# A tile's mask added by a DMA in the sixteen-head attention, and the last two blocks' keys made from old keys

## The edit

It makes MADE 10 in place of 11. Tile 15 of a head, in heads 1 to 15, is now Lt: a first ScalarE pass writes `relu(g c - 1)`, a DMA issued by GpSimd adds `(adj - 1) * 2^112` to it from DRAM, and a second pass takes `relu(. + 1)`. The array in DRAM is written once, in the first head. In layer 1 the keys of blocks 14 and 15 are the nucleus times the keys of step one (turned to rows in round 14), scaled and turned back, and the work of TensorE and ScalarE at the end of step one is put in another order. Logits of g = T are made and their maximum is taken in two parts. What is left out below is renamed buffers, semaphores, and weights moved in the arena to make room.

```diff
@@ -266,15 +267,19 @@
     tile_of = lambda n: n // 2 * 3 + n % 2
-    MADE = T - GROUPS
+    MADE = T - GROUPS - 1
+    LAST = T - 1
     slot_of = lambda n, par: (n + 1 - par) % 2
+    made_slot = lambda n: n % 2
     Gs = core.take(2 * T, m.w + nb * BANK).rearrange("p (u t) -> p u t", u=2)
+    Lt = core.take(N) if shared else None
     spans = [slice(c * TC, (c + 1) * TC) for c in range(QUARTERS)]
...
@@ -315,6 +322,9 @@
                 sp.dma_start(cb[:, u, :], c_dram[u, :].partition_broadcast(P)).then_inc(c_in[u], 16)
+            if shared:
+                sp.wait_ge(far_ready, 1)
+                sp.dma_start(far_dram, Lt[:, :]).then_inc(far_stored, 16)
             with sp.Fori(1, H // 2) as p:
...
@@ -362,12 +372,16 @@
                     v = slot_of(k, par)
+                    if k == 1:
+                        pool.wait_ge(last_passes, h * 2 - 1)
                     pool.wait_ge(max_done, h * GROUPS + (k + 1 - GROUPS))
...
                         gather_factors(h + 1, 1 - par)
+                    if k == 1:
+                        pool.dma_start(Lt[:, :], far_dram, accum_op=ALU.add).then_inc(last_masked, 16)
...
@@ -432,8 +446,15 @@
                         relu_half(n, 1)
+                        if n == 1:
+                            act.wait_ge(mm_done, h * T + 2)
+                            nc.scalar.activation(Lt[:, :], cb[:, par], ACT.Relu, bias=-1.0, scale=Gs[:, par, LAST:LAST + 1]) \
+                                .then_inc(last_passes, 1)
                         if n == 2:
                             move_sums(h - 1, 1 - par)
+                        if n == MADE - 2:
+                            act.wait_ge(last_masked, h * 16)
+                            nc.scalar.activation(Lt[:, :], Lt[:, :], ACT.Relu, bias=1.0).then_inc(last_passes, 1)
                     return
...
@@ -443,6 +464,7 @@
                     act.wait_ge(deg_moved, 1)
+                    act.wait_ge(far_stored, 16)
...
@@ -559,7 +581,7 @@
                         dve.wait_ge(mm_done, h * T + (ahead + 1 + 2))
-                    nc.vector.scalar_tensor_tensor(Pt[:, slot_of(n, par), cols_of(half)], passed(half), 1.0, m.adj[:, jt, cols_of(half)],
+                    nc.vector.scalar_tensor_tensor(Pt[:, made_slot(n), cols_of(half)], passed(half), 1.0, m.adj[:, jt, cols_of(half)],
                                                    ALU.add, ALU.mult).then_inc(prob_done, 1)
...
@@ -589,6 +611,7 @@
                     dve.wait_ge(mm_done, T + 2)
+                    nc.vector.tensor_scalar(Lt[:, :], m.adj[:, LAST], 1.0, FAR, ALU.subtract, ALU.mult).then_inc(far_ready, 1)
...
@@ -679,9 +702,12 @@
                         pe.wait_ge(prob_done, h * T + (jt + 3))
+                    elif jt == LAST:
+                        tile_ = Lt
+                        pe.wait_ge(last_passes, h * 2)
                     elif jt % 3 < 2:
                         n = jt // 3 * 2 + jt % 3
-                        tile_ = Pt[:, slot_of(n, par)]
+                        tile_ = Pt[:, made_slot(n)]
                         pe.wait_ge(prob_done, h * (2 * MADE) + (2 * n + 2 + 2 + T - 2 * MADE))
...
@@ -1313,6 +1339,19 @@
+    old_keys = Es[1].rearrange("p (t a) -> p t a", t=T)
+    key_rows = Es[2][:, 0:2 * 2 * W2N].rearrange("p (u a) -> p u a", u=2)
+    last_AT = Es[3].rearrange("p (t n) -> p t n", t=T)
+    AT_of = lambda g: last_AT if g == END else AT
+    part_max = small[:, 51:52]
+    keys_made, rows_moved = sem("old_keys_and_products"), sem("old_keys_and_products_moved")
+    PART = NG + 3
+    rows_made = lambda g: NG + 1 + 3 * (g - (END - 1))
+    keys_turned = lambda g: rows_made(g) + 1
...
@@ -1366,12 +1405,12 @@
             store_xa(END - 1)
-            store_xa(END)
             load_adj(T)
...
             sp.dma_start(XF[:, :, :], xf_dram.rearrange("t p d -> p t d")).then_inc(f_in, 16)
+            store_xa(END)
             sp.wait_ge(m_done, T)
...
@@ -1428,14 +1467,42 @@
                     pe.wait_ge(e_ready, g)
-                if g == T:
-                    pe.wait_ge(kq_moved, T)
-                    pe.wait_ge(z_moved, END - 1)
+                logits_of(g, range(N // BANK)).then_inc(l_done, 1)
...
+            def logits_of(g, banks):
                 i = g % T
-                for c in range(N // BANK):
+                for c in banks:
                     last = nc.tensor.matmul(core.bank(c), KQ[half_of(g), 1, i * P:(i + 1) * P],
                                             KQ[half_of(g), 0, c * BANK:(c + 1) * BANK], start=True, stop=True)
-                last.then_inc(l_done, 1)
+                return last
...
+            def turn_old_keys(n):
+                pe.wait_ge(e_ready, T)
+                if n >= 2:
+                    pe.wait_ge(rows_moved, n - 1)
+                for c in range(G):
+                    at = (n * G + c) * P
+                    for s_ in range(2):
+                        last = nc.tensor.transpose(core.bank(2 + n % 2)[:, c * P + s_ * W2N:c * P + (s_ + 1) * W2N],
+                                                   KQ[0:64, s_, at:at + P], m.ident[0:64, 0:64])
+                last.then_inc(keys_made, 1)
...
+            def key_products(g):
+                u = g - (END - 1)
+                pe.wait_ge(t_moved, g * NG + NG)
+                pe.wait_ge(rows_moved, NG)
+                if u:
+                    pe.wait_ge(kq_moved, END)
+                accumulate(nc, core.bank(3)[:, u * P:(u + 1) * P], [(AT_of(g)[:, jt], old_keys[:, jt]) for jt in range(T)]) \
+                    .then_inc(keys_made, 1)
...
+            def turn_keys(g):
+                u = g - (END - 1)
+                pe.wait_ge(rows_moved, NG + u + 1)
+                for s_ in range(2):
+                    last = nc.tensor.matmul(core.bank(3)[64:128, 2 * P + s_ * P:2 * P + (s_ + 1) * P],
+                                            key_rows[:, u, s_ * W2N:(s_ + 1) * W2N], m.ident[:, :], start=True, stop=True)
+                last.then_inc(keys_made, 1)
...
@@ -1487,18 +1554,20 @@
-            def a_product(g):
-                pe.wait_ge(t_moved, g * NG + NG)
-                if Begun.products:
-                    pe.wait_ge(xa_ready, Begun.products)
-                if Begun.sums:
-                    pe.wait_ge(z_moved, Begun.sums)
-                for jt in range(T):
+            def a_product(g, first=0, behind=T):
+                if first == 0:
+                    pe.wait_ge(t_moved, g * NG + NG)
+                    if Begun.products:
+                        pe.wait_ge(xa_ready, Begun.products)
+                    if Begun.sums:
+                        pe.wait_ge(z_moved, Begun.sums)
+                for jt in range(first, behind):
                     if g == T and jt % TC == 0:
                         pe.wait_ge(x_in[jt // TC], 16)
-                    last = nc.tensor.matmul(mbank, AT[:, jt], XA[:, jt], start=(jt == 0), stop=(jt == T - 1))
-                last.then_inc(m_done, 1)
-                Begun.products += 1
+                    last = nc.tensor.matmul(mbank, AT_of(g)[:, jt], XA[:, jt], start=(jt == 0), stop=(jt == T - 1))
+                if behind == T:
+                    last.then_inc(m_done, 1)
+                    Begun.products += 1
...
@@ -1544,6 +1613,9 @@
                 r_product(g, 0, 6)
+                if g == END - 1:
+                    turn_old_keys(0)
+                    turn_old_keys(1)
                 if i >= BEHIND:
...
@@ -1552,6 +1624,9 @@
                     post_sum(j)
+                if g == END - 1:
+                    turn_old_keys(2)
+                    turn_old_keys(3)
                 if i >= 1:
...
@@ -1581,28 +1656,34 @@
             post_keys(END - 2)
-            a_product(END - 1)
+            key_products(END - 1)
+            a_product(END - 1, 0, 4)
+            turn_keys(END - 1)
+            a_product(END - 1, 4, 12)
+            pe.wait_ge(z_moved, END - 1)
+            pe.wait_ge(kq_moved, END - 1)
+            logits_of(T, range(3)).then_inc(keys_made, 1)
+            a_product(END - 1, 12)
+            turn(END, (0, 1))
+            r_product(END, 5, 6)
+            turn(END, (2, 3))
+            r_product(END, 6, 7)
+            key_products(END)
+            r_product(END, 7, 8)
+            turn_keys(END)
+            r_product(END, 8, 9)
+            pe.wait_ge(kq_moved, T)
+            logits_of(T, [3]).then_inc(l_done, 1)
+            r_product(END, 9, T)
             post_turn(END - 1, 0)
             post_turn(END - 1, 1)
-            r_product(END, 5, 7)
-            turn(END, (0, 1))
-            r_product(END, 7, 8)
-            turn(END, (2, 3))
-            r_product(END, 8, 9)
-            post_keys(END - 1)
-            a_product(END)
-            r_product(END, 9, 11)
+            logits(T + 1)
+            a_product(END, 0, 8)
+            logits(T + 2)
+            a_product(END, 8)
+            post_sum(END - 1)
             post_turn(END, 0)
-            r_product(END, 11, 12)
-            post_keys(END)
```

(75 more changed lines are left out.)

## What the kernel has to compute

```
# layer 0, 16 heads of 32 columns
scores = leaky_relu(score1[:, :, None] + score2[:, None, :], 0.2) + (1 - adj) * -65500
attn   = softmax(scores);   hidden = attn @ seq            # then W_out, bias, elu
# layer 1, two steps s
for s in range(2):
    logits = (Xa @ W1) @ W2 @ (Xa @ W3).T
    A  = softmax over the nucleus of each row (the fewest largest entries with 0.9 of the weight)
    Xf = R @ Xf;   Xa = A @ Xa;   Z += Xf @ U1[s] + Xa @ U2[s]
```

## The kernel as it stood

| | |
|---|---|
| median of 3 runs | 3438.18 us (3437.71 to 3438.73) |
| the profiled execution | 3433.15 us, span 3431.4 us |
| granted TensorE clock, mean | 0.973 |
| PE busy | 3136.9 us, 91% |
| DVE busy | 2631.3 us, 77% |
| ACT busy | 2129.8 us, 62% |
| POOL busy | 508.6 us, 15% |

### Profiler output for the unedited kernel

One profiled execution on the slowest core, in us unless ns is written; L12 is line 12 of the kernel. 1 busy time (PEld: TensorE's weight loads), 2 busy tenths in 40 slices (PEclk: granted clock), 3 DMA queues, 4 the chain that ended last, 5 costly groups with the idle time before them and its releaser, 6 DMA issues. The chain is left out here.

```text
span 3431.4 us, 38948 instructions
## 1 busy us (share of the span) xinstructions
PE 3136.9 (91%) x14464; PEld 1311.8 (38%) x14520; DVE 2631.3 (77%) x3670; ACT 2129.8 (62%) x2277; POOL 508.6 (15%) x274
## 2 busy tenths in 40 slices
PE   7899999987799999896999999999999998899988
PEld 3322222343344444442444444444444444322223
DVE  4699999788999999959999999762333333488884
ACT  2577777667899999538999998331111112477762
POOL 1166676410000000000000000000000000011100
PEclk9999999997899999997999999999999999999999
DMA  6101000443122222241111111311111115000101
GB/s 165 39 25 37 28 33 37 136 56 104 25 31 34 31 31 31 31 138 40 31 31 31 31 31 31 94 63 37 36 60 46 46 34 104 26 26 25 67 25 49
DMA packets 120452, 169.72 MB, mean 49 GB/s; under 512 B 38697, under 2 KB 72361, under 8 KB 114921
## 3 DMA queue, kind: packets, MB, share of 16 engines
q1 hardware_dynamic: 75776, 130.26, 11.2%
q0 software_dynamic: 44544, 37.75, 8.0%
HBM read 158.10 MB, written 39.26 MB: 58 GB/s over the span
## 5 line engine op out<-in xcount | busy, mean ns | idle before, releaser
L217 PE MATMUL banks<-arena 128*128 128x512 f32 (+4 forms) x2480 | 905.0, 517 | 53.3 <-DVE arena L489 13.5
L691 PE MATMUL banks<-arena 128*32 128x512 f32 x7168 | 809.1, 598 | 57.7 <-DVE arena L562 45.9
L1665 DVE SCALAR_TENSOR_TENSOR arena<-arena 128x2048 bf16<-128x2048 f32 x272 | 641.9, 2360 | 1.1
L217 PEld LDWEIGHTS banks<-arena 128*128 128x128 f32 (+3 forms) x2480 | 397.0, 175 | 510.1 <-issue 465.6
L1789 ACT ACTIVATE arena<-arena 128x2048 uint8<-128x2048 f32 x240 | 480.5, 2002 | 113.2 <-DVE arena L1683 74.5
L1794 ACT ACTIVATE arena<-arena 128x2048 int8<-128x2048 f32 x240 | 479.0, 1996 | 0.0
L1499 PE MATMUL banks<-arena 128*128 128x512 f32 x1024 | 448.5, 596 | 21.8 <-ACT arena L1809 21.8
L691 PEld LDWEIGHTS banks<-arena 128*32 128x32 f32 x7168 | 206.5, 110 | 625.8 <-issue 383.1
L426 ACT ACTIVATE banks<-arena 128x1024 f32<-128x1024 f32 x330 | 369.1, 1119 | 123.4 <-DVE arena L562 119.8
L1450 PE MATMUL banks<-arena 128*128 128x512 bf16 (+1 forms) x1248 | 412.9, 477 | 3.6 <-issue 2.4
L562 DVE SCALAR_TENSOR_TENSOR arena<-banks,arena 128x1024 f32<-128x1024 f32 x330 | 388.1, 1217 | 12.4
(11 more groups left out here) (179 smaller groups left out, 2684.2 us busy)
## 6 DMA issues: line engine op xcount, KB each, us to landing
arena<-adjT POOLq DMA_DIRECT2D x48, 512.0 KB, 14.2
arena<-c SPq DMA_DIRECT2D x24, 1024.0 KB, 4.7
arena<-adjT SPq DMA_DIRECT2D x16, 1024.0 KB, 6.6
arena<-adj SPq DMA_DIRECT2D x16, 1024.0 KB, 5.1
arena<-x SPq DMA_DIRECT2D x12, 1024.0 KB, 9.5
y<-arena POOLq DMA_DIRECT2D x32, 256.0 KB, 4.1
x<-L_beta SPq DMA_DIRECT2D x16, 256.0 KB, 5.5
x<-arena POOLq DMA_DIRECT2D x16, 256.0 KB, 4.1
```

What stands on the lines that cost most here:

```text
L217: last = nc.tensor.matmul(out, lhsT, rhs, start=(n == 0), stop=(n == len(pairs) - 1))
L691: last = nc.tensor.matmul(sums(par, b)[i * Q:(i + 1) * Q, :], Vs[:, par, jt, b * Q:(b + 1) * Q], tile_[:, i * BANK:(i + 1) * BANK], start= ...
L1665: return own.put(nc.vector.scalar_tensor_tensor(masked[:, :], Es[u][:, :], tables[u][:, PLUS, h:h + 1], Es[u][:, :], ALU.is_gt, ALU.mult, ...
```

## On the chip

About level: a run takes 0.32% more time than it did.

The changed kernel takes 3447.56 us (median of 10 runs, 3443.14 to 3452.26) against 3435.69 us for the kernel before on the same chip (10 runs, 3432.41 to 3438.79). The ratio is 1.0032, 95% interval 1.0024 to 1.0040: about 11 us slower. The profiled execution has a span of 3443.8 us, 12.4 us more than before.

What follows compares the result with a forecast made beforehand. VectorE was taken as the limit in fifteen heads, with TensorE busy throughout at the seam. Heads 4 + head 1 6 + seam 4 = +14 us, less a little for estimates made on the dark side: 3449 us, range 3422 to 3470.

Steps and rivals of the forecast that it cites:

- A head would get 0.3 us slower: Attention, fifteen heads: VectorE saves 2.4 us a head but waits 2.7 us for ScalarE's passes, +4 us over all fifteen.
- the two waits behind the first pass: Attention heads: VectorE would wait 1.1 + 0.9 us behind ScalarE's first whole-tile pass of 2.0 us.
- the maximum under which it hides: Attention heads: a ScalarE pass hides only under VectorE's work on other data, a maximum of about 1.2 us.
- Head 1 would start about 6 us late: Passage to head 1: ScalarE waits about 5 us for the 1 MB mask's store, behind a 1.2 us pass: +6 us.
- The DMA that adds the mask would land in time: Attention heads: the DMA adding the mask should land in time; no cost was given for it.
- The second step's first maxima would come 9 us sooner: Seam between the two steps: the key chain without its 14 us product brings the first maxima about 9 us sooner.
- the turning of the old keys: Seam: 64 added small matmul records on TensorE, about 7 us, half of it in idle time.
- The two key products: Seam: key products added to TensorE's postponed work ahead of the fourth row's logits, about 6 us.
- The fourth row's logits would come 10 us later than before: Seam: logits end near 1549, 10 us later, against 5 us of slack; the early start is lost, +4 us remains.
- The premise that TensorE is busy throughout: Seam: TensorE has no free time, and all postponed products stand ahead of the fourth row's logits.
- its term for the heads: Attention, fifteen heads: +4 us, from waits of 2.7 us against 2.4 us saved in each head.
- the two others: Head 1's late start for the mask's pass and store, +6 us, and the seam between the two steps, +4 us.

## Looking back

### Why the prediction was right, and where it wasn't

The forecast was 3449 us and slower; measured were 3447.6 us against 3435.7 us, a ratio of 1.0032 (1.0024 to 1.0040). The main cause is that the change wins nothing on VectorE that it doesn't give back: in the attention, the making and storing of a mask of 1 MB holds up the passage from the first head to the second by 6.2 us, and ScalarE's two new passes eat nearly all that VectorE saves in every head; in layer 1, VectorE's idle time at the seam between the two steps only moves (31.9 us of waits for logits before, 32.4 us after). The attention's half alone costs 0.19% (6.5 us, between 3.1 and 10.0), the half in layer 1 alone 0.11% (3.8 us, between 0.7 and 6.9).

- *A head would get 0.3 us slower, as three waits of 2.7 us in all stand against 2.4 us saved.* The mechanism is right: with both passes shrunk to one column, a head takes 31.62 us instead of 33.40, and the kernel 29.5 us less than its twin with full passes (the mask made early in both). The size was off, and with it the sign of this term: the waits are 2.07 us, and a head takes 33.40 us against 33.64, so the heads behind the first passage win about 3 us instead of losing 4. The mis-sized term is the two waits behind the first pass, forecast 1.1 + 0.9 us, measured 0.73 + 0.69 us. The pass starts when it was forecast to, behind three products of 5.36 us in all; what was taken wrong is the maximum under which it hides, 1.2 us in the forecast and 2.10 us there, where GpSimd's gather runs beside it. In the last head, without a gather, the maximum takes 1.27 us, the wait is 1.46 us, and the stretch takes 0.2 us more than before (33.24 against 33.03 us), as the forecast had it.
- *Head 1 would start about 6 us late, for the mask's pass and its store.* Right: the profile shows 6.2 us, on top of 1.6 us that the granted clock had cost inside the first head (0.72 against 0.96). With the pass moved into the first head, VectorE begins head 1 at 159.96 us as in the kernel before (159.99), and the ratio fell from 1.0032 to 1.0016 (5.5 us).
- *The DMA that adds the mask would land in time.* It takes 7.9 us and is issued about 15 us before ScalarE's second pass. No wait of ScalarE for it is among those that the profile lists in the heads.
- *The second step's first maxima would come 9 us sooner.* They come 15 us sooner. Of the added work, the turning of the old keys was over-priced: it leaves 32 records and not 64, in two groups of 1.22 us each, where 7 us were forecast (and 64 at the price that it cites, 1.04 us for 8, would have been 8.3). The two key products were under-priced, about 3.8 us each for their 32 records where 6 us for both were forecast. Part of the 6 us comes from taking the maximum in two parts: from the start of the second to the exp it is 0.91 us, where the whole maximum needed 2.33. The rest was not taken apart.
- *The fourth row's logits would come 10 us later than before, against 5 us of slack, and 4 us would remain.* Less the 9.9 us by which the kernel is already behind, they end 6 us later (1555.6 against 1539.6 us). VectorE arrives there 12.9 us too early, and all that it had won is waited off. The premise that TensorE is busy throughout does not hold: ahead of the postponed sums it stands still for 3.70 us (1.64 us before) until ScalarE has copied the last product, and the first sum then takes 8.80 us at a granted clock of 0.72. With those logits alone put ahead of the postponed sums, into that gap, the half in layer 1 went from 1.0011 to 0.9991, 6.9 us less. What remains of the half, 3.8 us timed with an interval of 0.7 to 6.9, is not settled closer: its profile shows +2.1 us at the first row's end and +0.2 us at the end of layer 1's search, against 1392 us.

The sum came out within about 1 us (+11 us forecast over 3438.2 us, +11.9 us between the medians), but partly by luck: its term for the heads was 7 us too dear. With that term as measured, and the two others (-3 + 6 + 4), 7 us are explained, below the 8.2 us at which the interval of the ratio begins. Small losses that no term had are in the profile: 0.8 us in head 1 behind the passage and 0.5 us at the last products of the attention. The profile of the attention's half alone, like that of the whole change, shows 4.5 us at the attention's end, when the 1.2 and 1.6 us of the clock in the first head are taken off; what lies between that and the timed 6.5 us is open, and within its interval.

Not shown is where the profiled pair's other 6.0 us come from, which arise in code that the change leaves alone: 2.6 us between the attention's end and the seam, 3.4 us in the last two layers. The granted clock differs between the two executions in both (0.50 at 678 to 682 us and 0.85 at 2980 to 3000 us, against 1.00 in the kernel before), which would fit. Whether the change makes such falls of the clock more frequent was not tested.

### What to carry to other kernels

When one engine fills two buffers for another, as ScalarE does here for VectorE, it can't get far ahead: a long extra pass on the less busy one is paid by the busy one, and only what that one has to do on other data hides it. How long that other work takes has to be read at that very place (the maximum took 1.2 us alone and 2.1 us there). Work moved off a critical chain has to go behind everything that the idle engine will ask for soon (here the logits of the next rows), not only behind the first thing. A constant made for later use belongs where an engine waits anyway: this one's store cost about half of the loss because it was made at a handover.

### What the runs showed of the hardware

VectorE's maximum of 128 × 2048 (tensor_scalar) took 1.28 us alone, and 1.62 us before and 2.10 us after where GpSimd's gather of 1.1 and 1.6 us runs at its side (433.87 us before, 438.74 us after). It takes 2.10 us in the kernel with passes over one column too, which accounts for its head of 31.62 us where 33.64 - 2.38 = 31.26 us would be expected. The gather is a tensor_tensor of 1.08 us and a copy. The maximum begins when 0.54 us of the tensor_tensor are left before and 1.02 us after, and is longer than alone by 0.34 and 0.82 us. The copy took 0.63 us at 167.93 us, with no maximum beside it, and 1.63 us in both kernels where it begins beside one, and ended 0.49 us after it both times. The Trainium skill, "SBUF — State Buffer", section "Who interferes with whom", says that VectorE and GpSimd share one pair of ports, that a VectorE instruction in a mode with two ports, which tensor_scalar can enter, contends for it with GpSimd, and that whoever issues first has it for a whole instruction while the other is blocked. By that rule the trace agrees: the maximum is longer by about the rest of the tensor_tensor, and the copy waits out the maximum; that the port is the cause was not tested.

The granted TensorE clock after the last head, where TensorE has waited twice for over 1 us, was 1.00 throughout in the kernel before and in the one with the early logits of the fourth row, but fell to 0.50 (1.2 GHz) for 4 us or more in the profiles of the five others, the one with the layer 1 half alone among them, whose attention is unchanged. Layer 1 began 114.7 to 118.2 us after the attention's end in those and 113.5 us in the two others. So a difference of 1 to 5 us in a single profile between the stages of two kernels can be the clock's and not the change's.
